# New orders of work for four engines of a vision transformer, with two scalar loads moved to the end of the loading queue

## The diff under test

The two one-element loads of s_in_down and s_in leave ScalarE's queue, behind the patches, for the end of the sync engine's queue, behind w_o1. The steps that turn them into scales move from the first weight's wscale to the second's. All four lists are new, and so is WARM (577 dummies for 612 in all). Two conditions are written in another way with the same meaning (NT is 5).

```diff
@@ -135,49 +135,49 @@
 
 
 PE_ORDER = steps("""
-    embed.0 embed.3 embed.4 xn0.0 xn0.1 xn0.2 ckv.0 q0.0 wmaxT.0 xn0.3 xn0.4 wmaxB.0 k0.0 ckv.1 q0.1 k0.1
-    scores0.0 v0.0 scores0.1 scores0.2 v0.1 wmaxT.1 pT0.0 wmaxB.1 v0.2 v0.3 pT0.1 scores0.3 ctx0.0 rhsQ.0 out0.0
-    ctx0.1 pT0.2 out0.1 pT0.3 ctx0.2 xn1.0 ffn0.0 ctx0.3 out0.2 wT4.0 out0.3 out0.4 xn1.1 xn2.0 wT4.1 ffn0.1
-    q1.0 xn1.2 xn1.3 ffn0.2 xn2.1 wmaxT.2 ffn0.3 k1.0 k1.1 qT1.0 q1.1 v1.0 xn2.2 kT1.0 kT1.1 wmaxB.2 k1.2 qT1.1
-    q1.2 wT4.2 scores1.0 xn2.3 kT1.2 xn1.4 qT1.2 ffn0.4 q1.3 k1.3 scores1.1 pT1.0 v1.1 kT1.3 ctx1.0 qT1.3 out1.0
-    scores1.2 xn2.4 pT1.1 k1.4 v1.2 ctx1.1 q1.4 wT4.3 xn3.0 out1.1 gate.0 pT1.2 kT1.4 qT1.4 ctx1.2 scores1.3
-    out1.2 xn3.1 v1.3 gate.1 pT1.3 ctx1.3 wT4.4 wT4.5 out1.3 xn3.2 out1.4 gate.2 hidT.0 down.0 xn3.3 xn3.4
-    gate.3 hidT.1 down.1 gate.4 hidT.2 hidT.3 down.2 hidT.4 down.3 down.4
+    embed.0 embed.3 embed.4 xn0.0 wmaxT.0 xn0.1 xn0.2 ckv.0 wmaxB.0 k0.0 q0.0 v0.0 scores0.0 xn0.3 xn0.4
+    scores0.1 q0.1 ckv.1 wmaxT.1 k0.1 wmaxB.1 v0.1 rhsQ.0 scores0.2 v0.2 pT0.0 scores0.3 pT0.1 ctx0.0 ctx0.1
+    v0.3 out0.0 out0.1 pT0.2 ctx0.2 pT0.3 xn1.0 xn1.1 ffn0.0 ffn0.1 wmaxT.2 ctx0.3 out0.2 out0.3 out0.4 xn2.0
+    wT4.0 q1.0 xn2.1 xn1.2 v1.0 k1.0 k1.1 ffn0.2 qT1.0 q1.1 kT1.0 kT1.1 xn1.3 xn2.2 ffn0.3 qT1.1 k1.2 q1.2 wT4.1
+    wmaxB.2 scores1.0 xn1.4 kT1.2 xn2.3 qT1.2 ffn0.4 q1.3 k1.3 scores1.1 pT1.0 v1.1 kT1.3 ctx1.0 qT1.3 out1.0
+    pT1.1 scores1.2 ctx1.1 wT4.2 wT4.3 out1.1 xn2.4 v1.2 xn3.0 k1.4 q1.4 gate.0 pT1.2 qT1.4 kT1.4 ctx1.2
+    scores1.3 out1.2 xn3.1 v1.3 gate.1 pT1.3 ctx1.3 wT4.4 wT4.5 out1.3 xn3.2 out1.4 gate.2 hidT.0 down.0 xn3.3
+    xn3.4 gate.3 gate.4 hidT.1 hidT.2 down.1 down.2 hidT.3 hidT.4 down.3 down.4
 """)
 
 ACT_ORDER = steps("""
-    embed.0 embed.1 embed.2 embed.3 embed.4 xn0.0 xn0.1 xn0.2 rhsT.0 ckv.0 q0.0 xn0.3 xn0.4 k0.0 ckv.1 q0.1 k0.1
-    whalf.0 v0.0 whalf.1 exp0.0 exp0.1 v0.1 pT0.0 v0.2 v0.3 pT0.1 ctx0.0 exp0.2 rhsQ.0 exp0.3 ctx0.1 pT0.2
-    whalf.2 nm1.0 pT0.3 ln1.0 xn1.0 ctx0.2 nm1.1 whalf.3 ctx0.3 wT4.0 ln1.1 nm2.0 xn1.1 xn2.0 nm1.2 nm1.3 nm1.4
-    ln1.2 ln1.3 wT4.1 nm2.1 xn1.2 xn1.3 xn2.1 qT1.0 nm2.2 v1.0 xn2.2 kT1.0 kT1.1 qT1.1 ln1.4 wT4.2 nm2.3 xn2.3
-    xn1.4 kT1.2 exp1.0 qT1.2 pT1.0 v1.1 kT1.3 ctx1.0 exp1.1 qT1.3 whalf.4 nm2.4 xn2.4 pT1.1 nm3.0 v1.2 ctx1.1
-    xhalf.0 exp1.2 wT4.3 whalf.5 xn3.0 gate.0 pT1.2 kT1.4 qT1.4 nm3.1 ctx1.2 xhalf.1 exp1.3 xn3.1 v1.3 gate.1
-    pT1.3 nm3.2 ctx1.3 wT4.4 hhalf.0 xhalf.2 xn3.2 wT4.5 gate.2 hidT.0 nm3.3 nm3.4 hhalf.1 xhalf.3 hhalf.2 xn3.3
-    gate.3 xn3.4 hidT.1 gate.4 hhalf.3 hidT.2 hhalf.4 hidT.3 hidT.4
+    embed.0 embed.1 embed.2 embed.3 embed.4 xn0.0 xn0.1 xn0.2 ckv.0 k0.0 q0.0 rhsT.0 v0.0 xn0.3 xn0.4 whalf.0
+    whalf.1 q0.1 exp0.0 ckv.1 k0.1 exp0.1 v0.1 rhsQ.0 v0.2 pT0.0 pT0.1 ctx0.0 exp0.2 ctx0.1 exp0.3 v0.3 pT0.2
+    nm1.0 nm1.1 ctx0.2 pT0.3 ln1.0 ln1.1 xn1.0 xn1.1 ctx0.3 nm2.0 xn2.0 nm1.2 wT4.0 nm2.1 ln1.2 xn2.1 nm1.3
+    xn1.2 v1.0 whalf.2 whalf.3 nm1.4 qT1.0 nm2.2 ln1.3 kT1.0 kT1.1 xn1.3 xn2.2 qT1.1 wT4.1 ln1.4 nm2.3 xn1.4
+    kT1.2 xn2.3 exp1.0 qT1.2 pT1.0 v1.1 kT1.3 ctx1.0 exp1.1 qT1.3 whalf.4 pT1.1 nm3.0 ctx1.1 wT4.2 wT4.3 xhalf.0
+    nm2.4 exp1.2 xn2.4 xn3.0 whalf.5 v1.2 gate.0 pT1.2 qT1.4 kT1.4 nm3.1 ctx1.2 xhalf.1 xn3.1 exp1.3 gate.1 v1.3
+    pT1.3 nm3.2 ctx1.3 wT4.4 wT4.5 xhalf.2 hhalf.0 xn3.2 gate.2 nm3.3 nm3.4 hidT.0 hhalf.1 hhalf.2 xhalf.3 xn3.3
+    xn3.4 gate.3 gate.4 hidT.1 hidT.2 hhalf.3 hhalf.4 hidT.3 hidT.4
 """)
 
 DVE_ORDER = steps("""
-    st0.0 st0.1 st0.2 nm0.0 rhsT.0 nm0.1 nm0.2 st0.3 st0.4 wmax.0 nm0.3 nm0.4 wmaxT.0 wmaxB.0 wscale.0 wmax.1
-    shift0.0 wround.0 shift0.1 prob0.0 wround.1 wmaxT.1 wmaxB.1 prob0.1 wscale.1 deq.0 shift0.2 shift0.3 prob0.2
-    st1.0 prob0.3 st1.1 ln1.0 wmax.2 st2.0 ln1.1 bn2.0 st1.2 st1.3 st1.4 st2.1 ln1.2 ln1.3 bn2.1 q1.0 st2.2
-    wmaxT.2 st2.3 k1.0 k1.1 wround.2 bn2.2 q1.1 ln1.4 k1.2 wmaxB.2 wround.3 bn2.3 q1.2 shift1.0 st2.4 prob1.0
-    q1.3 k1.3 wscale.2 shift1.1 bn2.4 deq.1 prob1.1 st3.0 wround.4 shift1.2 k1.4 ln3.0 q1.4 prob1.2 wround.5
-    st3.1 hidden.0 ln3.1 shift1.3 st3.2 prob1.3 hidden.1 ln3.2 fp4.0 st3.3 st3.4 hidden.2 down.0 ln3.3 fp4.1
+    st0.0 st0.1 st0.2 nm0.0 wmax.0 nm0.1 nm0.2 wmaxT.0 st0.3 st0.4 rhsT.0 wmaxB.0 nm0.3 wscale.0 nm0.4 wmax.1
+    shift0.0 wround.0 shift0.1 wround.1 wmaxT.1 wmaxB.1 prob0.0 prob0.1 wscale.1 deq.0 shift0.2 shift0.3 prob0.2
+    st1.0 st1.1 prob0.3 ln1.0 ln1.1 wmax.2 st2.0 st2.1 wmaxT.2 bn2.0 bn2.1 st1.2 st1.3 st1.4 ln1.2 q1.0 k1.0
+    k1.1 st2.2 ln1.3 bn2.2 q1.1 ln1.4 st2.3 k1.2 wround.2 wround.3 bn2.3 q1.2 wmaxB.2 shift1.0 st2.4 prob1.0
+    q1.3 k1.3 shift1.1 wscale.2 deq.1 prob1.1 st3.0 bn2.4 wround.4 shift1.2 ln3.0 st3.1 prob1.2 k1.4 q1.4
+    hidden.0 ln3.1 wround.5 shift1.3 st3.2 prob1.3 hidden.1 ln3.2 fp4.0 st3.3 st3.4 hidden.2 down.0 ln3.3 fp4.1
     fp4.2 hidden.3 down.1 hidden.4 fp4.3 fp4.4 down.2 down.3 down.4
 """)
 
 POOL_ORDER = steps("""
-    st0.0 st0.1 st0.2 st0.3 st0.4 late0.0 late0.1 wmul.0 wmul.1 wadd.0 wadd.1 wmul.2 wmul.3 st1.0 st1.1 add2.0
-    st2.0 st1.2 st1.3 st1.4 add2.1 st2.1 q1.0 add2.2 st2.2 add2.3 q1.1 wadd.2 st2.3 q1.2 wadd.3 add2.4 q1.3
-    wmul.4 wmul.5 st2.4 st3.0 wadd.4 q1.4 wadd.5 st3.1 st3.2 hidden.0 fp4.0 hidden.1 st3.3 st3.4 hidden.2 fp4.1
+    st0.0 st0.1 st0.2 st0.3 st0.4 late0.0 wmul.0 wmul.1 wadd.0 wadd.1 late0.1 wmul.2 wmul.3 st1.0 st1.1 add2.0
+    add2.1 st2.0 st2.1 st1.2 st1.3 st1.4 q1.0 add2.2 st2.2 q1.1 add2.3 st2.3 q1.2 wadd.2 add2.4 wadd.3 q1.3
+    wmul.4 wmul.5 st3.0 st2.4 st3.1 wadd.4 q1.4 wadd.5 st3.2 hidden.0 fp4.0 st3.3 st3.4 hidden.1 hidden.2 fp4.1
     fp4.2 hidden.3
 """)
 
 
 WARM = {
-    ("start", 0): 80, ("ckv", 0): 19, ("pT0", 0): 14, ("v0", 2): 12, ("pT0", 2): 17, ("pT0", 3): 19,
-    ("xn1", 0): 7, ("ffn0", 0): 8, ("xn1", 2): 10, ("ffn0", 2): 11, ("gate", 1): 11, ("ctx1", 3): 10,
-    ("down", 0): 18, ("xn3", 3): 195, ("gate", 3): 8, ("down", 1): 18, ("hidT", 3): 155,
+    ("start", 0): 78, ("ckv", 0): 8, ("k0", 0): 12, ("k0", 1): 15, ("v0", 1): 10, ("ctx0", 2): 18,
+    ("xn1", 0): 26, ("ctx1", 3): 10, ("down", 0): 34, ("xn3", 3): 200, ("gate", 3): 8, ("down", 1): 10,
+    ("down", 2): 31, ("hidT", 3): 102, ("hidT", 4): 15,
 }
 
 
@@ -410,6 +410,8 @@
             sp.dma_start(w_b_s[:, :], w_b).then_inc(d_wb, 16)
             sp.dma_start(cst[:, C_COS:C_END], consts[:, C_COS:C_END]).then_inc(d_rope, 16)
             sp.dma_start(w_o1_s[:, :, :].rearrange("p c n -> p (c n)"), w_o1).then_inc(d_o1, 16)
+            sp.dma_start(gs[:, 3:4], s_in_down.unsqueeze(0).broadcast_to([P, 1])).then_inc(d_sin, 16)
+            sp.dma_start(gs[:, 4:5], s_in.unsqueeze(0).broadcast_to([P, 1])).then_inc(d_sin, 16)
             sp.wait_ge(whalf, 2)
             sp.dma_start(wraw[0][:, :], down_w).then_inc(d_down, 16)
             out_t = out.rearrange("b n d -> (b n) d")
@@ -496,8 +498,6 @@
             act.dma_start(emb_s[:, 0, half:], emb[0, :, half:]).then_inc(d_emb[0], 16)
             for k in range(2, KC, 2):
                 act.dma_start(emb_s[:, k, :], emb[k]).then_inc(d_emb[k], 16)
-            act.dma_start(gs[:, 3:4], s_in_down.unsqueeze(0).broadcast_to([P, 1])).then_inc(d_sin, 16)
-            act.dma_start(gs[:, 4:5], s_in.unsqueeze(0).broadcast_to([P, 1])).then_inc(d_sin, 16)
 
             act.wait_ge(d_cst, 16)
             act.activation(ident_b[:, :], ident, ACT.Copy).then_inc(bf_consts, 1)
@@ -662,10 +662,10 @@
                         wait_job(act, "hidT", i - 2)
                     else:
                         wait_job(act, "wT4", (5, 3)[i])
-                    if i < NT - 1:
+                    if i < 4:
                         act.wait_ge(hscaled, i + 1)
                     else:
-                        act.wait_ge(hscaled_late, 1)
+                        act.wait_ge(hscaled_late, i - 3)
                     act.activation(wq4[i % 2][:, 0:n].bitcast(U16), top_half(hid[:, i % 2, 0:n]).bitcast(U16), ACT.Copy,
                                    bias=32.0).then_inc(hhalf, 1)
                 elif step == "whalf":
@@ -802,12 +802,12 @@
                     dve.reciprocal(gs[:, i:i + 1], bank("wmaxB", i)[:, 0:1]).then_inc(took["wmaxB"], 1)
                 elif step == "wscale":
 
-                    if i == 0:
+                    if i == 1:
                         dve.wait_ge(d_sin, 32)
                         yield from scale_parts(3)
                         yield from scale_parts(4)
                         yield (dve.tensor_scalar(gs_x[:, :], gs[:, 4:5], DOWN_Y, None, ALU.mult))
-                    else:
+                    if i >= 1:
                         dve.wait_ge(wquant, 2 * i)
                     wait_taken(dve, "wmaxB", i)
                     yield (dve.tensor_scalar(gs[:, i:i + 1], gs[:, i:i + 1], 448.0 * 6.0, None, ALU.mult))
```

## The program it belongs to

```
h = patches(x) @ W.T                                    # 16 images, 36 tokens each, 256 wide
n = layernorm(h); c = n @ W_DKV                         # latent attention over the 576 tokens
k, v, q = c @ W_UK, c @ W_UV, n @ W_UQ                  # 16 heads of 16, causal softmax per image
h = h + softmax(q k^T / 4) v @ W_O
h = h + int8_linear(layernorm(h), rhs)                  # rows and columns scaled to 127
n = layernorm(h)                                        # attention with 16 query heads of 64, one k and v
h = h + softmax(rope(n Wq) rope(n Wk)^T / 8) (n Wv) @ Wo
n = layernorm(h)                                        # feed-forward, 256 -> 1024 -> 256, all in NVFP4
h = h + nvfp4(silu(nvfp4(n, gate_w, s_in)) * nvfp4(n, up_w, s_in), down_w, s_in_down)
# nvfp4: blocks of 16 get an e4m3 scale from their maximum and a global scale
#        448*6/max|w| (weights) or s_in, s_in_down (activations); values are rounded to 4 bits
```

## Baseline

| | |
|---|---|
| time, median of 3 runs | 179.94 us (178.93 to 182.88) |
| the profiled execution: its time, its span | 179.8 us, 178.0 us |
| busy: TensorE, VectorE, ScalarE, GpSimd | 161.6, 133.5, 100.4, 74.6 us |
| granted clock of TensorE, mean | 0.99 |
| chain that ended last, by engine | TensorE 51%, VectorE 23%, DMA 8%, ScalarE 8%, issue 5%, GpSimd 3% |

### Its profile

How to read it: one execution, slowest core, us unless ns; L and a number is a source line. 1 busy time by engine, 2 the same in 40 slices (tenths; PEclk the granted TensorE clock), 3 DMA queues, 4 the chain that set the end, 5 groups by cost and what they waited for, 6 DMA issues and landing times.

```text
span 178.0 us, 5801 instructions
## 1 busy us (share of the span) xinstructions
PE 161.6 (91%) x2459; PEld 118.3 (66%) x2459; DVE 133.5 (75%) x317; ACT 100.4 (56%) x225; POOL 74.6 (42%) x95
## 2 busy tenths in 40 slices
PE   7999699979969997999999999989998998957983
PEld 7987566655858754655747776546765778925972
DVE  0005979978998888678679876869788779899982
ACT  2023658877657787343542847857767747163540
POOL 2003214832715287586925845161025075444400
PEclk9999999999997999999999999999999999999999
DMA  5979960060000000000000000000000000100002
GB/s 206 352 254 424 422 254 4 7 239 0 4 4 4 0 4 2 0 4 0 4 0 6 0 4 0 4 0 2 4 4 0 0 0 4 35 0 4 33 0 74
DMA packets 3273, 10.49 MB, mean 59 GB/s; under 512 B 624, under 2 KB 1584, under 8 KB 2608
## 3 DMA queue, kind: packets, MB, share of 16 engines
q1 hardware_dynamic: 2528, 9.06, 13.3%
q10 hardware_dynamic: 720, 1.07, 1.6%
HBM read 9.54 MB, written 0.59 MB: 57 GB/s over the span
## 4 chain that ended last, share of the span: by engine, by line
PE 51%; DVE 23%; DMA 8%; ACT 8%; issue 5%; POOL 3%; SPq 2%; DVEq 0%; ACTq 0%
PE ring L989 10%; DMA w_o_rhs_s<-in_w_o_rhs 8%; PE ring L1009 8%; PE ring L980 6%; PE S L1215 3%; PE ring L1245 3%; DVE area_b L920 3%; PE ring L1199 2%; ACT area_b L516 2%; PE ring L1261 2%; PE ring L1250 2%; DVE blk_h L728 2%; PE ring L973 2%; PE ring L998 2%; PE ring L1191 2%
## 5 line engine op out<-in xcount | busy, mean ns | idle before, releaser
L998 PE MATMUL ring<-warm_b 128*128 128x72 bf16 x612 | 24.9, 205 | 1.9 <-POOL warm_b L423 1.0
L998 PEld LDWEIGHTS ring<-warm_b 128*128 128x128 bf16 x612 | 23.4, 105 | 3.8 <-ACT gate_T L516 1.7
L752 DVE BATCH_NORM_STATS2 st<-h 128x6 f32<-128x256 f32 x20 | 8.5, 424 | 13.7 <-ACT h L534 12.7
L516 ACT ACTIVATE area_d<-ring 100x288 f32<-100x288 f32 (+2 forms) x32 | 11.9, 413 | 11.6 <-PE ring L1250 8.3
L989 PE MATMUL ring<-w_o_s,area_c 128*128 128x256 f32 (+1 forms) x96 | 16.7, 347 | 0.0
L1009 PE MATMUL ring<-w_b_s,xnT 128*128 128x512 f32 (+1 forms) x40 | 16.6, 601 | 0.0
L478 POOL TENSOR_TENSOR rope<-rope 128x512 f32<-128x512 f32 x9 | 11.4, 1271 | 9.3 <-DVE rope L775 9.2
L989 PEld LDWEIGHTS ring<-w_o_s,area_c 128*128 128x128 f32 (+1 forms) x96 | 13.6, 172 | 1.6
L463 POOL TENSOR_TENSOR wraw<-wraw,blk_w 128x1024 f32<-128x1024 f32 x6 | 11.5, 1934 | 7.1 <-DVE blk_w L816 7.1
L473 POOL TENSOR_TENSOR wq<-w_magic,blk_w 128x1024 bf16<-128x1024 bf16 x6 | 11.6, 1926 | 5.1 <-DVE w_magic L738 5.1
L436 POOL TENSOR_SCALAR ve<-mv 128x1 f32<-128x1 f32 x15 | 3.4, 228 | 23.7 <-DVE mv L757 23.1
(11 more groups left out here) (181 smaller groups left out, 387.4 us busy)
## 6 DMA issues: line engine op xcount, KB each, us to landing
area_a<-in_emb SPq DMA_DIRECT2D x3, 416.0 KB, 6.7
w_b_s<-in_w_b SPq DMA_DIRECT2D x1, 1152.0 KB, 17.9
wraw<-in_gate_w SPq DMA_DIRECT2D x1, 1024.0 KB, 13.0
wraw<-in_up_w SPq DMA_DIRECT2D x1, 1024.0 KB, 15.8
w_o_s<-in_w_o SPq DMA_DIRECT2D x1, 1024.0 KB, 20.1
wraw<-in_down_w SPq DMA_DIRECT2D x1, 1024.0 KB, 4.8
area_a<-in_emb ACTq DMA_DIRECT2D x2, 416.0 KB, 6.1
w_a_s<-in_w_a SPq DMA_DIRECT2D x1, 576.0 KB, 11.0
```

The lines of the kernel that those rows point to most:

```text
L516: last = act.activation(o, a, f, scale=s)
L998: pe.matmul(ring[begun[0] % RING][:, 0:72], warm_b[:, :], warm_b[:, 0:72], start=True, stop=True)
```

## Expected

VectorE was taken to bound up to 60 us, TensorE from 72 to about 145 us, a chain through VectorE the last 30 us. 179.9 - 1.6 - 1.4 + 1.3 = 178.2, with shorter dummies 178.0 us, between 175.6 and 180.4.

## Measured

Change in run time: +2.0%.

The changed kernel takes 183.03 us (median of 4, 182.95 to 183.09). Against the kernel before, run beside it, the ratio is 1.020 (95% interval 1.016 to 1.024): it is 2% slower. The forecast was 178.0 us, faster. Some executions of a kernel fall into a slower state at a lower granted clock; every ratio and interval here leaves them out. The profiled execution took 182.95 us, its span is 181.2 us for 178.0 us.

What follows compares the result with a forecast made beforehand.

Steps and rivals of the forecast that it cites:

- The 1.3 us for the table load: ScalarE, last group: exp behind the copy of xn3.1 brings its 1.28 us table load onto the chain; about 1.3 us lost.
- The early gain of 1.6 us: First stage to third scores: maxima moved into VectorE's 1.56 us wait, five scale steps moved to second weight; 1.6 us gained.
- the wait for the second weight's broadcast maximum: VectorE, at 42 us: this wait of 1.12 us should mostly go, since the maximum is asked for earlier.
- The 1.4 us between 60 and 72 us: TensorE: int8 product's first tiles, then q1.0, v1 and k1 at once, replacing a 0.92 us wait and dummies; 1.4 us gained.
- the first two terms: The forecast's two gains: 1.6 us at the third scores and 1.4 us between 60 and 72 us.
- The strongest way to the other side: At 60 to 72 us the early gain dies in transposes and rstd steps, table load stays: 181.5 us; slower had 0.08.
- That fewer dummies let the clock fall: Experiments' rival, around gate.1: 577 dummies for 612, none ahead of gate.1, make the clock fall; no chance given.
- The 0.2 us that the forecast took off for shorter rows of dummies: Shorter dummy runs may add a little gain, taking the sum from 178.2 to 178.0 us.

## Looking back

### Why the prediction was wrong

The prediction was 178.0 us: 1.6 us gained early, 1.4 us gained between 60 and 72 us, 1.3 us lost to a table load of ScalarE that comes onto the chain. The kernel took 183.03 us. **The main cause is the new order of ScalarE's list around gate.1:** the exp of the last group stands behind the copy of xn3.1, and the copy of v1.3 behind gate.1. With these two put back, and all else as changed, the kernel took 177.05 us; the two moves alone, in the kernel before, took it from 180.2 to 180.6 us up to 185.2 and 185.4 us. The cost has two parts.

- **The clock, 4.1 us.** TensorE stands still for 3.54 us ahead of the last product of gate.1. The granted clock then goes from 1.00 to 0.50 (from 2.4 to 1.2 GHz) for some 10 us in which TensorE is busy throughout; the context product takes 2.20 us for 1.20 us there. With the hole filled by 104 dummies and the same order, the clock held and the kernel took 178.91 us. The Trainium skill's "TensorE: Matmul & The Clock Gate", section "What's actually happening", gives the clock these two states and says that they are set by how busy the array has been. The stretches here agree, with 0.50 and 1.00 and values between them only where a stretch holds a change.
- **The order itself, 1.9 us** (178.91 against 177.05 us). After xn3.1 ScalarE runs a table load (1.28 us), the exp (0.74 us), another table load (1.28 us), both Silus and only then the copy of v that frees a PSUM bank. With the hole left unfilled but the exp alone put back, the kernel took 177.96 us in one execution, its clock at 1.00: so at that clock some 0.9 us of the order's cost are the late exp's and some 0.9 us the late copy's, by that one execution.

Point by point:

- *The 1.3 us for the table load* is the step that failed. The prediction had the exp's table load, 1.28 us, come out of a wait and onto the chain, and nothing more. It named the right move, but it overlooked that the copy of v had gone behind gate.1, so that TensorE would wait for a bank, and it had no term for the clock. What it called 1.3 us was 6.0 us: 1.9 us of order and 4.1 us of clock. The late exp, its load included, was not far off, some 0.9 us; the bank's 0.9 us and the clock's 4.1 us stood at nothing. With the exp alone put back the clock held, with the copy of v alone put back it fell and the kernel took 181.59 us, each in a single execution.
- *The early gain of 1.6 us*, from weight maxima moved into a wait of VectorE, was met in the trace: the third group's scores are read at 44.60 us for 46.15 us. One term in it was wrong: the wait for the second weight's broadcast maximum stayed (1.20 us for 1.12 us); the step only comes sooner, at 35.34 us for 40.25 us.
- *The 1.4 us between 60 and 72 us*, from work that follows q1.0 at once, were met as well: the lead is 1.7 us at q1.0 (63.40 us for 65.08 us) and 3.3 us at q1.1 (70.55 us for 73.87 us), and 3.3 us at the turning of xn3.1 (127.39 us for 130.69 us).
- *Part of that lead is not the lists'.* The kernel before has a fall of the clock of its own, at 52 to 56 us, behind a wait of 1.76 us:

```profile
51.87 1.74 PE L1136 MATMUL ring<-cst,area_d 128*72 128x128 f32 x10 [1.76 <-DVE area_d L790]
...
52.00:54.00 2.00, 2.00 (x12) 0.64 0.00 0
54.00:56.00 2.00, 2.00 (x20) 0.51 0.00 0
```

  Its executions at 1.00 throughout took 178.6 to 178.8 us, those at 0.99, as the profiled one, 179.8 to 180.6 us. So at an equal clock the change, with the two moves undone, is worth about 1.6 us (178.6 to 177.05), and not the 3.0 us of the first two terms. By an estimate from these numbers the fall costs the kernel before some 1.5 us, all of it ahead of q1.0, where the lead is 1.7 us: without that fall little of the early gain would be left at q1.0, and the 1.6 us would be those gained between q1.0 and q1.1. No execution of the kernel before without the fall was traced, so this is not shown. That the two terms together came out in size is luck all the same: the fall in the kernel before, for which the prediction had no term, helped them.
- *The strongest way to the other side*, that the early gain dies in the transposes and rstd steps of 60 to 72 us, did not show against the profiled execution, where the whole lead was given back 60 us later; by the estimate above the fall in the kernel before may hide it.
- *That fewer dummies let the clock fall* is refuted: the changed kernel with the two moves undone keeps its 577 dummies and holds 1.00, and the kernel before with the two moves keeps its 612, 11 of them a little over 1 us ahead of the hole, and falls.

The sum with measured terms: 183.03 us, less 4.1 us of clock, less 1.9 us of order, gives the 177.05 us of the kernel with the two moves undone; the forecast without its failed term would have been 179.9 - 1.6 - 1.4 = 176.9 us, close to it with the help of the fall in the kernel before. The 0.2 us that the forecast took off for shorter rows of dummies were not run alone.

What was not run alone are the loads of the two scales. After they left ScalarE's queue the first weight lands 11.5 us after its issue for 13.0 us; the five other kernels with the moved loads have 11.1 to 11.9 us, the kernel before with the two moves 13.8 us. How much of the early lead hangs on that stays open. At the first maxima it can be 0.2 to 0.3 us, by an estimate: they begin at 16.39 us, and with 13.0 us the weight, issued at 3.6 us, would land near 16.6 to 16.7 us.

### What to carry to other kernels

When a step moves in the list of an engine that is not the bottleneck, read on from it to what it frees: here a copy that frees a PSUM bank went behind two table loads, and TensorE, not ScalarE, paid. Where TensorE is the bottleneck, price a hole in its work twice, by its length and by what the work behind it costs if the clock falls to half; here the second was twice the first. Put a function that needs another table ahead of a wait that hides its load: with the exp back there the kernel took 177.96 us for 183.03 us.

### What the runs showed of the hardware

- A table load took 1.28 us each time, also where exp and Silu merely take turns. The Trainium skill's "ScalarE activation tables: per-element evaluation and per-set limits", section "What a function is on this engine", gives 1283 ns between functions of different sets; the trace agrees. Nothing more was lost around it: in the changed kernel a copy ends at 128.08 us and the exp, with a load between, begins at 129.39 us.
- The fall is not read off from the length of one hole. With 0.98 and 1.51 us of standing still close together the clock held (one execution, the exp alone put back); with 0.97 and 1.62 us it fell to 0.50 (one execution, the copy of v alone put back); with a single 1.62 us, behind 66 dummies in the hole, it fell in the profiled execution, while eight of ten executions of that kernel kept 0.997 or more. It came while TensorE still stood (at about 133 us, in the changed kernel) or some 1.5 us after it had started again (in the kernel before with the two moves). What decides between them these runs do not show.
- A dummy matmul of 72 columns cost 34 ns in a long row (104 in 3.54 us), and 50 ns by the rows of short ones (10 in 0.50 us): a filling worked out from short rows came out a third too short.
